# A two-layer graph kernel: other queues for first loads, a later GpSimd start, hop pairs in half tiles, and a drain in pairs of tiles

**Trace summary.** One profiled execution on the slowest core, in us unless ns is written; L12 is line 12 of the kernel. 1 busy time (PEld: TensorE's weight loads), 2 busy tenths in 40 slices (PEclk: granted clock), 3 DMA queues, 4 the chain that ended last, 5 costly groups with the idle time before them and its releaser, 6 DMA issues.

```text
span 708.4 us, 14848 instructions
## 1 busy us (share of the span) xinstructions
PE 670.7 (95%) x4852; PEld 630.9 (89%) x4852; DVE 449.0 (63%) x1361; ACT 350.1 (49%) x827; POOL 386.3 (55%) x436
## 2 busy tenths in 40 slices
PE   4999999999999999999999999999999999999880
PEld 4889988999889998999889998999989998899870
DVE  6733677467566676476765775666764766654466
ACT  3663276263852468343762638524683437613422
POOL 4399288535783267732884347842677328823301
PEclk9899999999999999999999999999999999999995
DMA  8344414427171541726144271725517261405031
GB/s 288 108 133 159 153 61 147 151 76 252 50 246 53 161 175 59 238 74 220 61 143 153 74 247 49 235 65 155 180 60 237 74 222 59 145 34 178 1 120 59
DMA packets 64731, 94.87 MB, mean 134 GB/s; under 512 B 5440, under 2 KB 31680, under 8 KB 64704
## 3 DMA queue, kind: packets, MB, share of 16 engines
q1 hardware_dynamic: 64144, 94.13, 40.3%
q10 hardware_dynamic: 560, 0.39, 0.2%
HBM read 86.11 MB, written 8.39 MB: 133 GB/s over the span
## 4 chain that ended last, share of the span: by engine, by line
PE 82%; DVE 7%; DMA 3%; ACT 3%; issue 3%; POOL 0%; ACTq 0%; DVEq 0%; POOLq 0%; SPq 0%
PE hop L917 9%; PE hop L919 9%; PE hop L918 9%; PE hop L980 8%; PE hop L981 8%; PE hop L982 8%; PE gen L917 5%; PE gen L919 5%; PE gen L918 5%; DMA stage<-adj_dram 2%; DVE stage L749 2%; PE hop L1029 2%; PE misc L917 2%; PE misc L919 2%; PE misc L918 2%
## 5 line engine op out<-in xcount | busy, mean ns | idle before, releaser
L393 POOL TENSOR_TENSOR a_lo<-m_unit,a_hi 128x512 fp32r<-128x512 f32 x128 | 163.8, 1298 | 36.0 <-ACT a_hi L517 24.9
L917 PE MATMUL hop<-z_cat,a_hi 128*128 128x256 f32 x512 | 144.8, 283 | 0.0
L919 PE MATMUL hop<-z_cat,a_lo 128*128 128x256 f32 x512 | 144.1, 281 | 0.0
L918 PE MATMUL hop<-z_cat,a_hi 128*128 128x256 f32 x512 | 144.0, 281 | 0.0
L980 PE MATMUL hop<-y_cat,a_hi 128*128 128x258 f32 x480 | 136.5, 284 | 3.2 <-DVE stage L749 1.7
L981 PE MATMUL hop<-y_cat,a_hi 128*128 128x258 f32 x480 | 136.0, 283 | 0.0
L982 PE MATMUL hop<-y_cat,a_lo 128*128 128x258 f32 x480 | 134.3, 280 | 0.0
L455 POOL TENSOR_TENSOR xn<-xw,xn 128x256 f32<-128x256 f32 x64 | 47.3, 739 | 96.8 <-ACT xw L607 96.8
L918 PEld LDWEIGHTS hop<-z_cat,a_hi 128*128 128x128 f32 x512 | 96.4, 188 | 0.0
L917 PEld LDWEIGHTS hop<-z_cat,a_hi 128*128 128x128 f32 x512 | 96.4, 188 | 0.0
L919 PEld LDWEIGHTS hop<-z_cat,a_lo 128*128 128x128 f32 x512 | 96.4, 188 | 0.0
(11 more groups left out here) (174 smaller groups left out, 1502.5 us busy)
## 6 DMA issues: line engine op xcount, KB each, us to landing
m_unit<-adjT_dram SPq DMA_DIRECT2D x128, 256.0 KB, 5.2
stage<-adj_dram SPq DMA_DIRECT2D x128, 256.0 KB, 4.0
stage<-xT_dram SPq DMA_DIRECT2D x32, 256.0 KB, 5.3
xn<-x_dram SPq DMA_DIRECT2D x16, 512.0 KB, 4.6
out_dram<-v_sb SPq DMA_DIRECT2D x14, 512.0 KB, 3.3
out_dram<-v_sb SPq DMA_DIRECT2D x4, 256.0 KB, 2.1
xw<-Wk_dram SPq DMA_DIRECT2D x2, 256.0 KB, 7.0
xn<-bk_dram SPq DMA_DIRECT2D x1, 384.0 KB, 9.1
```

Of the source, the lines that this page charges most:

```text
L393: TT(a_lo[:, jt, cols], m_unit[:, u % MR, :], a_hi[:, jt, cols].bitcast(F32), ALU.subtract)\
L917: mm(o, l_hi, r_hi, start=first, stop=False)
L918: mm(o, l_hi, r_lo, start=False, stop=False)
L919: return mm(o, l_lo, r_hi, start=False, stop=last)
```

**Starting point.**

| quantity | before |
|---|---|
| median of 3 runs | 707.9 us (707.8 to 710.19) |
| profiled execution, own time | 710.3 us |
| its span | 708.4 us |
| mean granted TensorE clock | 0.983 |
| TensorE matmul (PE) busy | 670.7 us, 95% |
| VectorE (DVE) busy | 449.0 us, 63% |
| ScalarE (ACT) busy | 350.1 us, 49% |
| GpSimd (POOL) busy | 386.3 us, 55% |
| mean HBM rate | 133 GB/s |

**Task.**

```python
# first layer: attention-weighted adjacency, three powers
Xw = X @ Wv + bv
sj, si = Xw @ aw[:d, 0], Xw @ aw[d:, 0]
e = leaky_relu(sj[:, None, :] + si[:, :, None] + ab[0], negative_slope=0.2)
alpha = A * exp(e)
T = alpha / (sum(alpha, axis=-1, keepdims=True) + 1e-12)
H, Xk = 0, X
for k in range(3):
    H = H + Xk @ Wk[k] + bk[k]
    Xk = T @ Xk
x = layernorm(x + relu(H))
# second layer: scores against the raw adjacency, softmax over the nodes
q, k = split(x @ W_qk.T, 2);  v = x @ W_v.T
w = sum((q @ k.T) * 64 ** -0.5 * adj, axis=-1, keepdims=True)
x = layernorm(x + softmax(w, axis=1) * v)
```

**Patch.** The broadcast load of aw moves from SyncE's queue to the head of ScalarE's, and the load of w2 there goes last. GpSimd begins only when w2 is split. The si rows wait for the factors and not for y's low parts; in the first slot both sets come after the last xw2 tile, and the first three xw10 tiles wait for single y tiles. The bias sum comes after all a_lo units. A hop pair goes by halves of its sum: four steps of one tile, four of the other, then the rest of each. In slots without a front, moments and scales of tiles 4 to 7 are made in pairs, and normalisation, q and k parts, transposes and scores change order. SyncE waits for the last adjacency transfer before it issues x loads from the third batch on. Warm-up matmuls go from 30 to 27.

```diff
-        WARM_UP = 30
+        WARM_UP = 27
...
-            sp.dma_start(aw_row, aw.rearrange("a o -> o a").to_broadcast([P, 2 * D])).then_inc(s_par_u, 16)
...
+                    if has_prior(f - 1):
+                        sp.wait_ge(s_adjs[SR - 1], nth(f - 1, 16 * (SU // SR), 0))
                     for c in range(XC):
                         load_xt(f, c)
...
+            def pair_scale(g, i):
+                pair = slice(2 * i, 2 * i + 2)
+                pool.wait_ge(var_done, nth(g, 2, i))
+                TT(rstd[:, pair], var_e[:, pair], neg_half[:, 0:2], ALU.pow).then_inc(rstd_done, 1)
+                pool.wait_ge(rstd_done, nth(g, 2, i))
+                TT(shift[:, pair], n_mean[:, pair], rstd[:, pair], ALU.mult).then_inc(shift_done, 1)
...
                 if front:
+                    if not has_prior(f):
+                        pool.wait_ge(s_w2_ready, 1)
                     for c in range(XC):
                         pool.wait_ge(xt_hi_done, nth(f, XC, c + 1))
...
-                if back:
+                    if back and not front and it >= NT - 2:
+                        pair_scale(g, it - TPH)
+                if front and back:
                     norm_scale(g, 1, var_done, rstd_done, shift_done)
                 elif front:
-                    for u in range(LO_LEFT, NT):
+                    for u in range(LO_LEFT, UNITS):
                         a_lo_unit(f, g, back, u)
                     bias_sum()
-                    for u in range(NT, UNITS):
-                        a_lo_unit(f, g, back, u)
...
-            act.dma_start(w2_raw, Wk[2].rearrange("(c p) n -> p c n", p=P)).then_inc(s_par_w2, 16)
+            act.dma_start(aw_row, aw.rearrange("a o -> o a").to_broadcast([P, 2 * D])).then_inc(s_par_u, 16)
             act.dma_start(bv_row, ...)
             act.dma_start(ab_col[:, :], ...)
+            act.dma_start(w2_raw, Wk[2].rearrange("(c p) n -> p c n", p=P)).then_inc(s_par_w2, 16)
...
+            def pair_moments(g, i):
+                pair = slice(2 * i, 2 * i + 2)
+                dve.wait_ge(stats_done, nth(g, NT, 2 * i + 2))
+                V.memset(var_e[:, pair], EPS)
+                for n in (2 * i, 2 * i + 1):
+                    V.bn_aggr(mv[:, n, :], stats[:, n, :]).then_inc(aggr_done, 1)
+                dve.wait_ge(aggr_done, nth(g, NT, 2 * i + 2))
+                V.tensor_scalar(n_mean[:, pair], mv[:, pair, 0], -1.0, None, ALU.mult)
+                V.tensor_tensor(var_e[:, pair], mv[:, pair, 1], var_e[:, pair], ALU.add).then_inc(var_done, 1)
...
                         if not front and it == NT - 1:
+                            pair_moments(g, 2)
                             x1t_lo_part(g, front, 0)
                             x1t_lo_part(g, front, 1)
+                            normalise_x1(g, front, 4)
+                            normalise_x1(g, front, 5)
...
                 else:
-                    for n in range(TPH, NT):
-                        normalise_x1(g, n)
+                    pair_moments(g, 3)
                     qk_lo_part(g, front, 0)
+                    normalise_x1(g, front, 6)
+                    normalise_x1(g, front, 7)
                     score_unit(g, 0)
+                    score_unit(g, 1)
                     x1t_lo_part(g, front, 2)
                     x1t_lo_part(g, front, 3)
-                    for u in range(1, TPH):
-                        score_unit(g, u)
+                    score_unit(g, 2)
+                    score_unit(g, 3)
                     qk_lo_part(g, front, 1)
...
             def si_rows(f, h):
-                pe.wait_ge(y_lo_done, nth(f, NT, (h + 1) * TPH))
+                pe.wait_ge(factor_done, nth(f, NT, (h + 1) * TPH))
...
             def hop1_pair(g, it):
-                for jt in range(NT):
-                    pe.wait_ge(a_lo_done, nth(g, UNITS, it // TPH * NT + jt + 1))
-                    for i in (it, it + 1):
-                        if i >= 2 and jt == 0:
-                            pe.wait_ge(z_done, nth(g, NT, i - 1))
-                        o, rows = hop[i % 2], slice(i * P, (i + 1) * P)
+                for jts, i in ((range(4), it), (range(4), it + 1), (range(4, NT), it), (range(4, NT), it + 1)):
+                    if i >= 2 and jts[0] == 0:
+                        pe.wait_ge(z_done, nth(g, NT, i - 1))
+                    o, rows = hop[i % 2], slice(i * P, (i + 1) * P)
+                    for jt in jts:
+                        if i == it:
+                            pe.wait_ge(a_lo_done, nth(g, UNITS, it // TPH * NT + jt + 1))
...
             def xw10(f, back, nt):
-                if nt == 0:
-                    pe.wait_ge(y_lo_done, nth(f, NT, NT))
+                if nt < 3:
+                    pe.wait_ge(y_lo_done, nth(f, NT, TPH + nt + 1))
...
-                        if nt == NT - 2:
+                        if back and nt == NT - 2:
                             si_rows(f, 0)
                         xw2_tile(f, tail, nt)
                     if not back:
+                        si_rows(f, 0)
                         si_rows(f, 1)
...
                     for j in range(3):
                         v_tile(g, front, j)
-                    for u in range(TPH):
-                        score_unit(g, front, u)
                     x1_transpose(g, front, 2)
+                    score_unit(g, front, 0)
+                    score_unit(g, front, 1)
                     x1_transpose(g, front, 3)
+                    score_unit(g, front, 2)
+                    score_unit(g, front, 3)
```

More of the change, by code:

```diff
@@ L719, in alpha_unit, with normalise_x1 @@
                                        ALU.max, ALU.mult).then_inc(m_done, 1)
-            def normalise_x1(g, n):
+            def normalise_x1(g, front, n):
                 if n == TPH:
                     dve.wait_ge(shift_done, nth(g, 2, 2))
+                elif n == NT - 2:
+                    dve.wait_ge(shift_done, nth(g, 2, 2 if front else 3))
                 V.tensor_scalar(xn[:, n, :], xn[:, n, :], rstd[:, n:n + 1], shift[:, n:n + 1],
@@ L874, in slot @@
                 x1_stats(g, NT - 1)
-                dve.wait_ge(stats_done, nth(g, NT, NT))
-                moments(g, 1, aggr_done, var_done)
                 if front:
+                    dve.wait_ge(stats_done, nth(g, NT, NT))
+                    moments(g, 1, aggr_done, var_done)
                     x1t_lo_part(g, front, 1)
                     for n in range(TPH, NT):
-                        normalise_x1(g, n)
+                        normalise_x1(g, front, n)
                     alpha_unit(f, 14)
@@ L968, in hop1_pair @@
                         last = mm(o[:, 0:YL], a_lo[:, jt, rows], y_cat[:, jt, 0:YL], start=False, stop=(jt == NT - 1))
-                        if jt == NT - 1:
-                            last.then_inc(hop_done, 1)
+                    if jts[-1] == NT - 1:
+                        last.then_inc(hop_done, 1)
             def hop1_tile(g, it):
```

**Predicted.** The prediction took TensorE's work, busy for 95% of the span, to bound the kernel inside the loop over batches. Its terms, 3.9 + 1.3 + 1.6 + 3.0 = 9.8 us, gave 698.1 us, between 694.3 and 702.0.

**Effect.** New time over old: 0.9727, so faster.

The changed kernel took 690.17 us (median of 4 runs, 688.18 to 692.0) against 708.58 us before (707.8 to 710.19): 18.4 us less. The ratio of the runs is 0.9727, with a 95% interval of 0.9705 to 0.9749; the quotient of the two medians, 0.9740, lies inside it. The forecast was 698.1 us, between 694.3 and 702.0. The direction was right, and the gain nearly twice the forecast one.

The account below looks back on a forecast made before the run.

Parts of the forecast that it names:

- The head: Start of the kernel: with GpSimd held back, VectorE's weight parts end near 12.5 us and TensorE starts near 13.8, 3.9 us earlier.
- The rest of the head: Projections behind TensorE's start: the 1.52 us wait before the last si rows and part of an earlier one go, about 1.3 us.
- The hops: Second slot, the only one using pairs: with half tiles the waits of 1.4 and 0.7 us mostly go, 1.6 us.
- The loop: Inside the loop over batches: TensorE's work bounds the kernel and the change leaves that work alone; no gain counted.
- The x loads: SyncE's further wait before the x loads: falls on a queue ahead of need and should cost nothing.
- The fear that held-back x loads would cost 2 us a slot: Six repeated slots: x loads delay the loads behind them, TensorE waits over 2 us each, 12 in all, ending at 710.
- The drain: After the loop: scores some 2 us earlier, last transposes 3 to 4, VectorE's queue gives some back; 3 us gained.

**Why the prediction was wrong, and where it was right.**

The kernel became 18.4 us faster, not 9.8. The main cause is the waits of TensorE that the change takes away, in five places: the start of the head, the rest of it, the hops of the second slot, the loop and the drain. The forecast gave the loop nothing and sized the other four too small; in the hops, the loop and the drain a wait was worth more than the idle time that the profile shows for it. The largest gain is in the head. With GpSimd's hold and the new order of the parameter loads both undone, the kernel took 695.88 us against 690.17 (5.7 us), and TensorE's first xw2 matmul, the first product of a batch, came at 18.25 us and not at 12.55. With the old hop pairs and the old order of the drain it took 699.6 (9.4 us: by the trace 3.0 in the hops, 5.3 in the drain). With the si rows waiting for y's low parts again from the second batch on it took 693.8 (3.6 us). These three sum to 18.7 us, without the rest of the head, which was not undone alone; each carries a microsecond or two of spread. By the traces the forecast fell short by 1.2 us at the start of the head, 0.65 in the rest of it, 1.4 in the hops, 2.8 in the loop and 1.8 in the drain. That is about 7.9 us, as far as 690.2 lies below 698.1 (the forecast counted from 707.9 us, the gain from the later median of 708.58).

**The head: mechanism right, size too small.** The forecast said that VectorE's tiny operations are stretched by GpSimd beside them and shrink when it is held back, and that TensorE starts 3.9 us earlier, near 13.8. The stretching was shown: a cast of twelve columns took 0.16 to 0.17 us with GpSimd idle and 1.99 with the hold and the load order both undone. The start came 5.1 us earlier, at 12.55. Two sizes failed. The new order of the loads got no term: with the old order and GpSimd held, TensorE started at 13.31, so the new order is worth 0.8 us behind the hold (VectorE's work on aw starts at 6.17 us and not at 7.80). The other 0.5 us is VectorE's work itself, forecast to end near 12.5 us with GpSimd held; it ended at 11.8 in that kernel. What the forecast also missed is that either part alone does nearly all of it. Without the hold but with the new order the kernel took 689.69 us, no slower than the full change, because the w2 load, now last, keeps ScalarE from the first xt_hi until 10.34 us and GpSimd with it. Of this contention the Trainium skill says in "GPSIMD Engine Reference", section "1. Specifications", that GpSimd shares its SBUF interfaces with VectorE and that they collide for VectorE's two-port modes or two SBUF inputs. The trace agrees: w_lo, with two SBUF inputs, took 2.26 us beside GpSimd and 0.17 alone, while the logit operation, which has one of its two inputs in PSUM, took 0.17 us in the middle of GpSimd's xt_lo. The u_log operations and the cast have one SBUF input and were stretched too; the traces do not show whether they ran in a two-port mode.

**The rest of the head: nearly right.** 1.3 us were forecast from the wait of 1.52 us before the last si rows; the stretch from the first xw2 matmul to hop 1 shortened by 1.95 (21.49 to 19.54 us). In the other kernels with this front of the first slot it took 19.3 to 20.7 us, by the granted clock, so the gain is 0.8 to 2.2 us and the close figure is in part luck. It was not tried alone, and neither were the three warm-up matmuls.

**The hops: the wait was read as the price.** The three waits of 0.7 us were forecast to give 1.6 us in all, less than their 2.1. They gave 3.0, and 3.0 came back when the pairs were interleaved step by step again. The stop that was measured, shown as 0.74 us of idle time, cost 1.0: 0.9 between two starts that are otherwise 0.12 apart, and 0.1 behind the first matmul.

**The loop: the step that failed.** The forecast said that TensorE's work bounds the loop and that the change leaves that work alone, and so gave the loop nothing. But the si rows, which spread a factor over the partitions, run in each slot with a front, and in seven slots they waited 0.16 us for VectorE's y. The forecast used the one such wait of 1.5 us in the head and left out the seven behind it. With that wait put back from the second batch on, the slots were spaced 82.12 us and not 81.70, 2.8 us in seven slots. A wait that the profile puts at 1.1 us in all costs 2.8.

**The x loads: right, as far as the times can tell.** The forecast gave the new wait before the x loads no cost and no gain. Added to the kernel before by itself it gave 708.3 us, a ratio of 0.9998 (0.9988 to 1.0008); taken from the changed kernel whose si rows wait as before, it gave 693.87 against 693.8. Taken from the changed kernel alone it gave 691.99 against 690.17, but there the loop was as long as before the edit (566.58 and 566.39 us) and the 1.5 us between the two traces lay in the head, where the wait does not yet act; the cause of that is open. The first profile of before has four waits at the start of hop 1 (1.75 us), which looked as if late adjacency tiles were to blame and the wait had healed them. A second profile of that kernel had none, and its loop was 2.5 us shorter. So 2.5 us of the 4.6 us by which the first traces of before and after differ in the loop are no part of what the change gives each time. The fear that held-back x loads would cost 2 us a slot did not come true: in the loop no wait for an x load stood on TensorE. Small stops at hop 1 may be rarer with the wait (at most 0.34 us in seven profiles with it, up to 1.75 in four without); that is open.

**The drain: right in place, too small.** 3 us were forecast: scores 2 us earlier, transposes 3 to 4, and something given back by VectorE's queue. It gave 4.8 us against the first profile of before and 5.4 against the second, and 5.3 came back when it was undone. The second half of q and k starts 4.9 us earlier, and nothing was given back behind it (28.6 us before, 28.8 after). The term left out is the clock: behind the wait of 3.68 us before the first score seven of eight score matmuls ran at the lower clock level, 0.43 us apart and not 0.23, and the eight took 3.36 us and not 2.02, which is 1.3 us. The chain itself then gives 3.6, within the 3 to 4 that were forecast before the deduction. After the change TensorE's longest stop there is 0.98 us, and the granted clock of that part is 1.00 where it was 0.87.

**What to carry to other kernels.**

Read the price of a stop of TensorE from the starts of the matmuls on its two sides, and not from the idle time that the profile prints: here 0.38 us for 0.16, 1.0 for 0.74, and for 3.68 another 1.3 through the clock. Count the times of a wait as well as its longest, since seven small ones in the loop (2.8 us) were worth more than the one large one of their row, in the head (at most 2.2 us). And before a difference between two traces is explained, profile the old kernel twice, and put back two parts that may do the same job both singly and together.

**What the runs showed of the hardware.**

- VectorE's small operations beside GpSimd's tensor_tensor of 128x512 (1.3 us each) do not all suffer: among operations of two columns 0.15 and 1.04 to 1.25 us alternate. A long one ends with the operation of GpSimd that it runs beside: in the kernel before at 11.06, 12.29, 13.51 and 17.03 us, where GpSimd's end at 11.03, 12.26, 13.48 and 17.00. What they cost is the rest of GpSimd's operation and not their own size.
- The head can differ by 1.4 us between kernels that do the same work there, 1.2 us of it with the clock. In the changed kernel the stretch from the first xw2 matmul (12.55 us) to hop 1 took 19.54 us at a mean granted clock of 0.91; in the kernel with both loop parts undone, which does the same up to there, it began at 12.76 us and took 20.73 at 0.85. The lower level lasted 3.4 us in the first and 6.8 in the second. Whether that is also the spread between runs of one kernel is not shown.
- The last four 256 KB adjacency loads of a batch land 2.7 to 6.2 us after their issue, the very last one of the changed kernel 4.1 us in one slot and 5.7 in another. VectorE's score units wait for them in up to ten places of an execution (ten in the first profile of the kernel before, three in its second), and TensorE only sometimes behind VectorE (four times in the first of these, never in the second).
